# A two-layer decoder on one core: the second expert layer's router turned the other way round, tiles re-laid in SBUF, and a new order of the work

**Profile.** How to read it: one execution, slowest core, us unless ns; L and a number is a source line. 1 busy time by engine, 2 the same in 40 slices (tenths; PEclk the granted TensorE clock), 3 DMA queues, 4 the chain that set the end, 5 groups by cost and what they waited for, 6 DMA issues and landing times.

```text
span 242.8 us, 5266 instructions
## 1 busy us (share of the span) xinstructions
PE 231.7 (95%) x1889; PEld 150.4 (62%) x1889; DVE 173.6 (71%) x577; ACT 143.1 (59%) x293; POOL 79.3 (33%) x137
## 2 busy tenths in 40 slices
PE   8997899999999999999998899999889999999995
PEld 8555677764445657475675433478666667378775
DVE  4456989883958667517224999799875888768995
ACT  0857699955455759575774456774457354525350
POOL 4797930010020275566875130147610000000000
PEclk9999999999999999999999999999999999999999
DMA  4997960305800000000000000000000000000003
GB/s 134 189 260 212 315 154 24 114 40 166 280 0 3 3 0 0 0 4 0 0 4 0 1 0 0 3 3 3 4 1 3 0 0 0 0 4 0 0 3 86
DMA packets 22342, 12.22 MB, mean 50 GB/s; under 512 B 11320, under 2 KB 21309, under 8 KB 22317
## 3 DMA queue, kind: packets, MB, share of 16 engines
q1 hardware_dynamic: 21277, 11.53, 16.7%
q0 software_dynamic: 80, 0.20, 0.8%
q10 hardware_dynamic: 960, 0.16, 0.4%
HBM read 8.74 MB, written 3.15 MB: 49 GB/s over the span
## 4 chain that ended last, share of the span: by engine, by line
PE 70%; DVE 9%; DMA 6%; issue 5%; ACT 4%; POOL 4%; SPq 0%; DVEq 0%; POOLq 0%; ACTq 0%
PE bank L1099 12%; PE bank L1111 10%; PE bank L731 6%; PE bank L995 6%; PE bank L963 5%; PE bank L976 5%; PE bank L726 3%; PE bank L689 3%; DMA V<-q_scratch 2%; PE bank L753 2%; POOL Es L566 2%; PE bank L1015 2%; DMA X<-in_x 2%; PE bank L1034 2%; PE bank L818 2%
## 5 line engine op out<-in xcount | busy, mean ns | idle before, releaser
L553 POOL TENSOR_TENSOR X<-X,att 128x128 f32<-128x128 f32 x72 | 30.9, 462 | 26.3 <-ACT att L1564 26.2
L477 POOL TENSOR_TENSOR rs<-rs,halves 128x4 f32<-128x4 f32 x14 | 14.3, 1024 | 60.1 <-DVE rs L1872 56.9
L1099 PE MATMUL bank<-XT,Wb 128*128 128x512 f32 x64 | 30.2, 599 | 0.7 <-ACT XT L1432 0.7
L1111 PEld LDWEIGHTS bank<-Wb,att 128*128 128x128 f32 x224 | 26.4, 192 | 2.7 <-issue 2.4
L1600 ACT ACTIVATE att<-bank 128x512 f32<-128x512 f32 x32 | 18.4, 603 | 16.3 <-PE bank L1099 10.7
L1111 PE MATMUL bank<-Wb,att 128*128 128x128 f32 x224 | 27.4, 277 | 0.0
L2038 DVE SCALAR_TENSOR_TENSOR att<-bank,cols,att 128x512 f32<-128x512 f32 x18 | 13.5, 750 | 19.4 <-PE bank L995 9.1
L1564 ACT ACTIVATE att<-bank,comb 128x128 f32<-128x128 f32 x72 | 20.1, 381 | 5.4 <-PE bank L995 5.4
L995 PEld LDWEIGHTS bank<-W2a,att 128*128 128x128 f32 x144 | 18.2, 191 | 6.2 <-issue 4.2
L995 PE MATMUL bank<-W2a,att 128*128 128x128 f32 x144 | 18.8, 277 | 0.0
L1553 ACT ACTIVATE att<-bank,cols 128x512 f32<-128x512 f32 x18 | 12.5, 694 | 10.6 <-DVE att L2038 10.4
(11 more groups left out here) (234 smaller groups left out, 455.3 us busy)
## 6 DMA issues: line engine op xcount, KB each, us to landing
o_scratch<-big SPq DMA_DIRECT2D x2, 512.0 KB, 2.8
Wb<-in_L_ffn_W SPq DMA_DIRECT2D x1, 1024.0 KB, 5.0
Wb<-in_L_ffn_W SPq DMA_DIRECT2D x8, 128.0 KB, 3.2
X<-in_x SPq DMA_DIRECT2D x2, 256.0 KB, 3.2
k_scratch<-QKVT SPq DMA_DIRECT2D x1, 512.0 KB, 3.3
q_scratch<-QKVT SPq DMA_DIRECT2D x1, 512.0 KB, 3.4
Wb<-k_scratch SPq DMA_DIRECT2D x1, 512.0 KB, 3.4
v_scratch<-QKVT SPq DMA_DIRECT2D x1, 512.0 KB, 5.2
```

The costliest lines, as they stand in the source:

```text
L477: nc.gpsimd.tensor_tensor(rs[:, 0, cut], rs[:, 1, cut], halves[:, :], ALU.pow).then_inc(l_root[h], 1)
L553: nc.gpsimd.tensor_tensor(X[:, h * HT + t, :], X[:, h * HT + t, :], part0[:, i % 2, t, :], ALU.add).then_inc(f_acc, 1)
L1099: mm(bank[i % 4][:, :], W1b[:, e, f * P:(f + 1) * P], XT[:, half(h)], start=True, stop=True).then_inc(m_up, 1)
L1111: last = mm(bank[4 + h][:, t * P:(t + 1) * P], hid[:, e % 2, f, tile], W2b[:, e, f, :], start=(f == 0), stop=(f == F1 - 1))
```

**Old kernel.**

| | before |
|---|---|
| time, median of 3 runs | 244.63 us (244.57 to 245.01) |
| time of the profiled execution | 244.58 us, its span 242.8 us |
| PE busy | 231.7 us (95%) |
| PEld busy | 150.4 us (62%) |
| DVE busy | 173.6 us (71%) |
| ACT busy | 143.1 us (59%) |
| POOL busy | 79.3 us (33%) |
| DMA moved | 12.22 MB, mean 50 GB/s |
| chain of waits | PE 70%, DVE 9%, DMA 6%, issue 5%, ACT 4%, POOL 4% |

**Task.**

```python
x = x + _L0_attn_ref(_layernorm(x), ...)
x = x + _L0_xattn_ref(_layernorm(x), ctx_768, ...)
x = x + _L0_ffn_ref(_layernorm(x), ...)
x = x + _L1_attn_ref(_layernorm(x), ...)
x = x + _L1_xattn_ref(_layernorm(x), ctx_768, mask_BxS2_bk0, ...)
x = x + _L1_ffn_ref(_layernorm(x), L1_ffn_Wg, L1_ffn_W1, L1_ffn_W2)

def _L1_ffn_ref(x, Wg, W1, W2):
    T = B * S; cap = max(1, T // E)
    xt = x.reshape(T, D)
    probs = jax.nn.softmax(xt @ Wg, axis=-1)
    pT = probs.T
    _, top_idx = jax.lax.top_k(pT, cap)
    sel = jnp.zeros((E, T), dtype=bool).at[jnp.arange(E)[:, None], top_idx].set(True)
    masked = jnp.where(sel, pT, -jnp.inf)
    assigned = sel.any(axis=0)
    tok2exp = jnp.where(assigned, jnp.argmax(masked, axis=0), jnp.argmax(pT, axis=0))
    weights = jnp.take_along_axis(probs, tok2exp[:, None], axis=1)[:, 0]
    for e in range(E):
        gate = jnp.where(tok2exp == e, weights, 0.0)
        out = out + gate[:, None] * (jax.nn.gelu(xt @ W1[e], approximate=False) @ W2[e])
```

**Modification.** The second experts' router took each tile's tokens as the stationary operand and streamed 8 columns of gate weights, four tiles to a half. Now the gate weights, padded with zeros to 32 columns (`Wroute`), are stationary, the tokens stream, and each of a half's four tiles writes another group of 32 rows of one bank; ScalarE copies the result to SBUF (`copy_route`) and TensorE transposes it (`route_turn`), so that VectorE finds the logits by token in PSUM. VectorE pads the weights once (`pad_route`), in the first attention. The first experts' router (`gate`, `gate_turn`) had this form before. Small tiles move so that the large ones start at multiples of 512 bytes in a partition; `logT` becomes a view of `V2`. The lists of all four compute engines are put in another order in most stages; the parts at the first attention and in the last block are shown, and the rest, in the other blocks, is of the same kind.

```diff
+        stats = sb("stats", [P, NT, 6])
+        mv = sb("mv", [P, NT, 2])
+        rs = sb("rs", [P, 2, NT])
+        halves = sb("halves", [P, HT])
+        pairs = sb("pairs", [P, NP4])
         X = sb("X", [P, NT, D])
         XN = sb("XN", [P, NT, D])
         XT = sb("XT", [P, N])
         warm = XT[:, N - P:N]
-        stats = sb("stats", [P, NT, 6])
-        mv = sb("mv", [P, NT, 2])
-        rs = sb("rs", [P, 2, NT])
-        halves = sb("halves", [P, HT])
         CTX = sb("CTX", [P, NT, DC])
         CTXT = sb("CTXT", [DC, N])
 
...
-        perm = sb("perm", [P, P], bf16)
         causal = sb("causal", [P, NPAIR, S], bf16)
         onesb = sb("onesb", [P, P], bf16)
         trib = sb("trib", [P, P], bf16)
-        em8 = sb("em8", [P, NT, E0])
-        jconst = sb("jconst", [P, NC, E1], int32)
...
+        logT = V2[:, :, :].rearrange("p c s -> p (c s)")[:, 512:512 + P]
+        WvT = V2[:, :, :].rearrange("p c s -> p (c s)")[:, 0:NHP * DC].rearrange("p (h c) -> p h c", c=DC)
+
+        perm = sb("perm", [P, P], bf16)
+        em8 = sb("em8", [P, NT, E0])
+        jconst = sb("jconst", [P, NC, E1], int32)
+        cols = sb("cols", [P, 34])
+        Wgate = sb("Wgate", [P, GW])
+        BT = sb("BT", [P, NS])
+        Wg = sb("Wg", [P, E1])
+        evens = sb("evens", [P, 2])
+        mx0 = sb("mx0", [P, NU, NPAIR])
+        Wroute = sb("Wroute", [P, GW])
...
                 if h == 0:
                     pe.wait_ge(c_added, NT)
                 for t in range(HT):
-                    tt = HT * h + t
-                    last = mm(bank[7][:, tt * E1:(tt + 1) * E1], XT[:, tt * P:(tt + 1) * P], Wg[:, :],
-                              start=True, stop=True)
-                last.then_inc(r_psum, 1)
+                    last = mm(bank[7][t * GW:(t + 1) * GW, h * P:(h + 1) * P], Wroute[:, :],
+                              XT[:, (h * HT + t) * P:(h * HT + t + 1) * P], start=True, stop=True)
+                last.then_inc(g_rows, 1)
+
+            def route_turn(h):
+                pe.wait_ge(g_rowsc, 3 + h)
+                nc.tensor.transpose(bank[7][:, (2 + h) * P:(3 + h) * P], logT[:, :], ident[:, :]).then_inc(r_psum, 1)
 
             def count(i):
 
...
             product(1, 0)
             product(0, 1)
             product(1, 1)
+            product(0, 2)
             ssm_operands()
+            product(1, 2)
             context(0)
-            product(1, 2)
-            product(0, 2)
             context(1)
+            keys0(0)
             power(1)
-            keys0(0)
+            values0(0)
             power(2)
+            values0(1)
             power(3)
             power(4)
-            values0(0)
-            values0(1)
             keys0(1)
+            power(5)
             scores(0)
-            power(5)
+            transpose_values(0)
+            scores(1)
             power(6)
-            scores(1)
-            transpose_values(0)
+            scores(2)
             transpose_probs(0)
             transpose_probs(1)
-            scores(2)
+            transpose_values(1)
+            transpose_probs(2)
+            weigh_values(0)
+            transpose_probs(3)
             scores(3)
-            weigh_values(0)
-            transpose_probs(2)
-            transpose_probs(3)
-            transpose_values(1)
             weigh_values(1)
...
             transpose_xn(5, 0, 0)
+            route(0)
             up1(0, 0, 0)
             up1(0, 1, 0)
-            route(0)
+            route_turn(0)
             transpose_xn(5, 1, 6)
             down1(0, 0)
             route(1)
             up1(0, 0, 1)
+            route_turn(1)
             up1(0, 1, 1)
             up1(1, 0, 0)
+            up1(1, 1, 0)
             count(0)
-            up1(1, 1, 0)
             up1(1, 0, 1)
+            up1(1, 1, 1)
             count(1)
-            up1(1, 1, 1)
             up1(2, 0, 0)
+            up1(2, 1, 0)
+            up1(2, 0, 1)
             count(2)
             down1(0, 1)
             count(3)
             down1(1, 0)
             count(4)
-            up1(2, 1, 0)
-            up1(2, 0, 1)
+            up1(2, 1, 1)
+            up1(3, 0, 0)
             count(5)
             down1(1, 1)
             count(6)
-            up1(2, 1, 1)
-            up1(3, 0, 0)
+            up1(3, 1, 0)
+            up1(3, 0, 1)
             count(7)
             down1(2, 0)
             count(8)
             down1(2, 1)
             count(9)
-            up1(3, 1, 0)
-            up1(3, 0, 1)
             up1(3, 1, 1)
+            up1(4, 0, 0)
             count(10)
-            up1(4, 0, 0)
             up1(4, 1, 0)
+            up1(4, 0, 1)
             count(11)
-            up1(4, 0, 1)
+            down1(3, 0)
+            count(12)
             up1(4, 1, 1)
-            count(12)
             up1(5, 0, 0)
+            count(13)
+            down1(3, 1)
+            count(14)
+            down1(4, 0)
             up1(5, 1, 0)
+            count(15)
+            prefix()
+            down1(4, 1)
+            down1(5, 0)
             up1(5, 0, 1)
-            count(13)
-            down1(3, 0)
-            count(14)
             up1(5, 1, 1)
-            down1(3, 1)
-            prefix()
-            count(15)
-            down1(4, 0)
             up1(6, 0, 0)
-            down1(4, 1)
             up1(6, 1, 0)
             up1(6, 0, 1)
-            down1(5, 0)
-            down1(5, 1)
             up1(6, 1, 1)
             up1(7, 0, 0)
             up1(7, 1, 0)
-            down1(6, 0)
             up1(7, 0, 1)
             up1(7, 1, 1)
+            down1(5, 1)
+            down1(6, 0)
             down1(6, 1)
             down1_last()
 
...
+            def copy_route(h):
+                act.wait_ge(g_rows, 3 + h)
+                if h == 1:
+                    act.wait_ge(r_psum, 1)
+                AF(logT[:, :], bank[7][:, h * P:(h + 1) * P], ACT.Copy).then_inc(g_rowsc, 1)
+
...
             columns()
             project(0, 0)
             project(1, 0)
-            ssm_operands()
-            context(0)
             project(0, 2)
             project(1, 2)
+            context(0)
+            context(1)
+            ssm_operands()
             power(1)
             power(2)
-            context(1)
+            keys0(0)
             power(3)
-            power(4)
             widen_keys(0)
             widen_keys(1)
-            keys0(0)
+            power(4)
             widen_queries()
             keys0(1)
+            align_values()
+            value_blocks(0)
             power(5)
             power(6)
-            align_values()
...
                 dve.wait_ge(prep_act, 1)
                 then(V.memset(Wgate[:, :], 0.0))
                 then(V.tensor_copy(Wgate[:, 0:E0], cols[:, 23:31]))
+
+            def pad_route():
+                dve.wait_ge(ld_rows, 96)
+                then(V.memset(Wroute[:, :], 0.0))
+                then(V.tensor_copy(Wroute[:, 0:E1], Wg[:, :]))
...
             def route():
                 dve.wait_ge(r_psum, 2)
-                less_max(bank[7][:, 0:NT * E1].rearrange("p (t e) -> p t e", e=E1), slice(0, NT), r_sub)
+                less_max(bank[7][:, 2 * P:4 * P].rearrange("p (t e) -> p t e", e=GW)[:, :, 0:E1], slice(0, NT), r_sub)
                 over_sum(slice(0, NT), r_exp)
...
             ln_apply(0, 1)
             project(0)
             project(1)
+            pad_gate()
             mask_context()
             heads()
             widen_keys(2)
-            pad_gate()
             widen_keys(3)
+            cross0_v()
             widen_queries()
-            cross0_v()
             row_max(0)
...
```

More of the change, by code:

```diff
@@ L651, in _ @@
             weigh_probs(1)
+            add_bias(0)
+            add_bias(1)
             weigh_probs(2)
-            add_bias(0)
             weigh_probs(3)
-            add_bias(1)
             weigh_probs(4)
@@ L1234, in _ @@
             gate(0)
+            cross0_scores(1)
             gate_turn(0)
-            cross0_scores(1)
             up0_third(0, 0)
-            up0_third(0, 1)
             up0_first(0, 0)
             up0_first(0, 1)
+            up0_third(0, 1)
             cross0_transpose(1)
@@ L1250, in _ @@
             up0_third(0, 4)
+            up0_first(0, 3)
             up0_first(0, 4)
+            transpose_xn(2, 1, 7)
             down0(0, 2)
-            transpose_xn(2, 1, 7)
+            down0(0, 3)
             up0_first(0, 5)
-            down0(0, 3)
-            up0_third(0, 5)
             gate(1)
             up0_first(0, 6)
+            up0_third(0, 5)
+            up0_third(0, 6)
             down0(0, 4)
             gate_turn(1)
-            up0_third(0, 6)
+            up0_first(0, 7)
+            down0(0, 5)
             up0_third(0, 7)
-            down0(0, 5)
-            up0_first(0, 7)
-            down0(0, 6)
+            up0_third(0, 8)
             up0_first(0, 8)
             up0_first(1, 0)
-            up0_third(0, 8)
+            down0(0, 6)
+            down0(0, 7)
```

(133 more changed lines are left out.)

32 lines of the change are left out of this document (8 added, 24 removed).

**Outcome.** New time over old: 1.0046, so close to no change.

The changed kernel took 245.70 us (median of nine runs, 245.19 to 246.31) against 244.57 us for the kernel before on the same chips (nine runs, 244.12 to 245.33). The ratio is 1.0046, 95% interval 1.0034 to 1.0058: it is slower by 1.1 us.

A forecast was written before the change was run, and what follows sets the result against it. TensorE was taken to bound the kernel, busy 231.7 of 242.8 us. The sum was 244.6 - 0.5 (head) - 0.4 (router) - 0.2 (aligned tiles) = 243.5 us, between 242.2 and 244.9.

The forecast's parts named there:

- The step on the head: First attention: values' products and copies ahead of the context start the last copy 1.1 us sooner; half counted, 0.5 us.
- The step on the router: Second experts: 0.95 us a half becomes 0.43 and a 0.33 us turn, 0.4 us for both off TensorE's path.
- The term for the aligned tiles: DMAs of the head: 0.2 us gained, with no row to price it.
- The way to the other side: Later router delays search 0.6 us, head gives nothing: 0.4 us added; with reordered stages waiting, 245.2 us; chance of slower 0.18.

The follow-up runs named there:

- early store: Values' products and copies put ahead of the context, so their store goes out sooner; alone on the kernel before: 245.30 against 245.19 us, ratio 1.0001.

**Why the prediction was wrong.**

The forecast was 243.5 us, faster, between 242.2 and 244.9; measured was 245.7 us, 1.1 us slower than before and outside the range. Of the terms of its sum none came true, and a cost that it put at nothing, the values' wait in the first attention, was the largest loss by the timed runs.

**The main cause was a move that the prediction did not weigh.** In the first attention the new lists align the values on ScalarE, turn them on TensorE and lay out their blocks ahead of the second scores, of ScalarE's copies for the last two state-space powers and of the first exponentials. An engine works through its list in order, so everything behind that place waits for the values' load, which landed at 26.1 to 27.5 us in the four kernels with that move, although the scores and the exponentials don't need it. That move alone, made in the kernel before, cost 1.7 us (247.05 against 245.33 us, ratio 1.0075). In the changed kernel the landing sets the length of the attention: two profiles with the same lists there had the values at 26.33 and 27.48 us and took 15.11 and 16.36 us from the first row maximum (VectorE's first step on the scores) to the fourth output copy (ScalarE's copy of finished outputs). A third profile, with the store late, had them at 26.81 us, 0.6 us behind its first row maximum, and took 16.07 us. With the lists behind the first scores back in the old order, the changed kernel took 245.49 against 245.25 us (ratio 1.0011, 0.9994 to 1.0027, against 1.0046 with the new order).

How much of the 1.1 us that is, the runs bound but don't fix. By the ratios 0.9 us came back, with several tenths of uncertainty; the later blocks lose 0.5 us in the profiles, which leaves about 0.6 us (an estimate from the two). The move back of the values alone, to a place behind the third scores, gave nothing (246.65 against 245.33 us, ratio 1.0051): the third scores then waited 1.05 us for VectorE, and the products with values 0.94 us for their blocks. So it is this stretch's whole order that counts, and how the loss divides among its other moves stays open.

**The step on the head failed.** It said that the values' copies, put ahead, let the queries land 0.5 us sooner. The copies did start 1.0 us sooner. But the queries' load waits for the queries' own store, which in the kernel before landed at about 17.4 us (issued at 13.96, 3.4 us), and the load was issued at 17.56 us: no more than 0.2 us was to be had. In the run with this move alone it was issued at 17.41 us, the keys' load took 4.5 us instead of 3.4 and the queries' 7.0 instead of 6.0, and the time stayed where it was (245.30 against 245.19 us, ratio 1.0001, 0.9987 to 1.0015). In the five profiles with the early store the first row maximum came 13.84 to 15.06 us behind the issue of the keys' store to DRAM, in the six without it 13.50 to 14.03 us: no sooner.

The Trainium skill says in "DMA: Bandwidth & Descriptors", section "Issuing engines are not separate DMA queues", that DMAs run on the same 16 DMA engines and interleave, whichever engine started them. By that, a transfer moved forward takes from those beside it. The keys' load agrees (4.2 to 4.6 us in the five profiles with the early store, 3.4 to 3.9 in the six without), the queries' only in part (7.0 to 7.6 us in three, but 5.6 and 5.9 in two, against 6.0 to 6.6).

**The step on the router had the right sizes, but TensorE then had to wait.** The step took 0.4 us off TensorE's path and expected the later search for the thresholds to be hidden. TensorE's part fell from 0.95 us to 0.43 us and a turn of about 0.3 us a half, as told, and TensorE does end the waits in this block: before, its timeline shows no wait there behind its first product. But the copy and the turn bring the logits later, and TensorE's list runs into it. With the router alone changed the kernel took 245.69 against 245.24 us (ratio 1.0020, 1.0002 to 1.0038). The logits came 0.83 us later behind the block's last copy of turned tokens, TensorE waited 0.63 us for the first marks, and the block from the first turned tokens to the last add took 63.38 us instead of 62.73. The new order of the counts and products hid more than half of this: in five of the six profiles with both, the block took 62.96 to 63.01 us, and the adds, which the prediction had begin no later, began 0.09 us later in the changed kernel. What is left, 0.25 us or so, is a loss where 0.4 us of gain were counted. In the changed kernel the chain of waits runs there through the router's softmax, a table load of 1.28 us on ScalarE and the next gelu, for which TensorE waits 0.18 us; what else makes up the loss is not told apart.

**The term for the aligned tiles was nothing.** It was put at 0.2 us with no row to price it; the tiles re-laid alone took 245.01 against 245.24 us (ratio 0.9992, 0.9972 to 1.0011). The Trainium skill, "DMA: Bandwidth & Descriptors", section "How a descriptor splits into AXI transactions", says that a descriptor which doesn't start at a multiple of 256 bytes fetches bytes that it doesn't use. By that some DMAs would land sooner. Nothing of it shows here: in this run the input's load landed after 3.1 us against 3.2 and the queries' store after 3.4 in both, but the queries' load after 6.5 against 6.0.

**The middle was left out of the sum.** The blocks between the first attention and the last block are longer by 0.27 us in their new order: 122.58 to 122.61 us in the six profiles with the old lists and 122.86 to 122.89 us in the five with the new ones. The timed run with the old lists back (246.73 us, ratio 1.0063, 1.0038 to 1.0089) did not show it; its runs lie 3 us apart.

**The way to the other side that was named, 245.2 us,** held the search pushed back by 0.6 us (measured: 0.83 us with the router alone, 0.73 us in the changed kernel) and "reordered stages that wait once more", which is what the first attention did. The error was to give it a small chance: the diff showed many moves, and only one of them, the favourable one, was followed to its end.

**What to carry to other kernels.**

In a diff that reorders in-order lists, look for each operation that waits for a DMA and ask what now stands behind it that doesn't need that data; moving such a wait ahead by a few places cost 1.7 us here, more than the 1.1 us that the prediction hoped for from everything else. The Trainium skill has the rule to issue a DMA early and to wait on its semaphore late ("DMA: Bandwidth & Descriptors", section "Rules for kernel authors"). The runs agree as to the wait: put early it cost 0.75%, while an earlier store alone changed nothing.

Before an earlier issue is counted as a gain, look at what else the transfer waits for: here the queries' own store left 0.2 us at most. And work taken off the busiest engine gains only if what replaces it doesn't make that engine wait: here TensorE was 95% busy and got less to do, yet with the router alone changed it waited 0.63 us for the search.

**What the runs showed of the hardware that was not expected.**

The 38 warm-up matmul records at the start are the same in every kernel, and yet took between 6.12 and 7.29 us in eleven profiles. Up to 6.65 us this delays little: in those seven profiles the keys' store was issued at 12.06 to 12.24 us. In the four with 6.82 to 7.29 us it was issued at 12.32 to 12.79 us. With the same lists in the first attention, warm-up times of 6.19, 6.82 and 7.29 us (before, tiles re-laid alone, router alone) went with first row maxima at 25.66, 26.22 and 26.82 us; part of that is the queries' load, which took 6.0, 6.5 and 6.6 us. The windows show where the records differ: before and changed kernel both have 11 matmul records between 2 and 4 us, but between 4 and 6 us the kernel before has 17, and the changed kernel only 12:

```profile
4.00:6.00 2.00, 2.00 (x17) 2.00 (x16) 1.84 (x13) 0.00 (x0) 0.83 (x1) 1.00 0.51 129
```

```profile
4.00:6.00 2.00, 2.00 (x12) 2.00 (x11) 1.90 (x14) 0.00 (x0) 0.85 (x1) 1.00 0.45 110
```

(First before, then after: stretch, its length, then PE, PEld, DVE, ACT and POOL busy with counts, the granted clock, DMA share, GB/s.) The granted clock is printed as 1.00, the 2.4 GHz level, in both, so the rows don't say why the records speed up later. The use is plain: with the same lists at the start, two single profiles can differ by about 1 us at the first row maximum.

With the store early, the values' load took 4.0 to 5.4 us and the queries' 5.6 to 7.6 us over five kernels that share those first lists; with the store late, 3.4 to 3.8 and 6.0 to 6.6 us over six. So the landing on which the new lists wait also became less even. The one profile of the changed kernel caught an early landing (4.3 us), and so its attention showed little of the loss.
